# Routing inside the group loop, rows scattered early, shared expert by group: a ViT tower kernel on one core

## Chip, cores, metric

One Trainium2 chip, one core. The metric is the device time of one launch in microseconds. The kernel before was timed in three runs.

## What is computed

A vision tower of two layers: 64 sequences (B) of 17 tokens (S: a class token and 16 patches), 256 wide (E), fp32. Patches are tokenized, then come attention, a transformer feed-forward block with eight dense experts, a gated linear attention with routed memories, and last a mixture of eight experts (NE1) with the two best of each token, and a shared expert. The change bears on the last part:

```python
def _L1_ffn_ref(x, Wr, Wg, Wu, Wd, Sg, Su, Sd):
    xt = x.reshape(T, H)
    scores = jax.nn.softmax(xt @ Wr, axis=-1)
    topk_w, topk_idx = jax.lax.top_k(scores, TOP_K)
    topk_w = topk_w / (topk_w.sum(axis=-1, keepdims=True) + EPS)
    g = jax.nn.silu(jnp.einsum('th,ehd->etd', xt, Wg))
    u = jnp.einsum('th,ehd->etd', xt, Wu)
    out_all = jnp.einsum('etd,edh->eth', g * u, Wd)
    gathered = out_all[topk_idx, tok, :]
    out = jnp.sum(gathered * topk_w[..., None], axis=1).reshape(B, S, H)
    shared = jax.nn.silu(x @ Sg) * (x @ Su) @ Sd
    return out + shared
...
h = h + _L1_ffn_ref(_layernorm(h, axis=-1), L1_ffn_Wr, ...)
```

There are 1088 tokens. An expert is 512 wide inside (FF).

## The kernel before

**Phase 1** works by groups of seven sequences, 119 tokens (TOK) on the partitions; ten groups, the last of 17 tokens. A group goes through three parts: `begin` (tokenize, normalize, first projections), `front` (both attentions and the dense experts, summed on DVE one expert after another at L1096), `back` (the linear attention; its last steps are the output projection, a normalization, the router's product with w_r and the top two, which DVE leaves in `picked`, L1222 to L1225). The same three functions exist once for each engine. `all_groups` runs them by pairs of groups: in four iterations of a loop of two halves, back of one group and begin of its successor are interleaved with front of the other. The order inside an engine is set by a table, PLACES, with one number for each step of a part; `weave` takes the steps by their numbers. The normalization's root is taken on POOL (L891), between two DVE steps. At the end stand a half without a successor and the back of the last group alone. SP stores each group's normalized rows to DRAM (`x_d`, L372) and reads the expert weights as soon as space is free (L384).

**Phase 2** (`expert_phase`, from L1235) begins when all groups are done. ACT reloads all rows to SBUF (L1457), DVE makes the tables (weights, place of each row, expert of each tile; L1507 to L1549), and POOL scatters the rows, by choice and group, in 20 indirect DMAs (L1481) into `xs_d`, 24 tiles of 128 rows in which the rows of one expert stand together. Meanwhile five of nine tiles of the shared expert are worked on (FIRST = 5), then 24 routed tiles in a loop (UNROLL = 4), then the last four shared ones. All tiles go through one pipeline: SP loads 128 rows (`load`, L1289), PE turns them (L1351, L1352) and DVE copies them; PE makes gate and up (L1358, each of 512 columns); ACT and DVE make silu(gate) times up (L1425, 1430, 1432, 1436 and L1556, 1561, 1564); PE turns the result (L1365); ACT copies it (L1440); PE makes down (L1373); ACT copies y (L1445); SP stores it (`store`, L1293). PE's body of tile t is: gate of t+1, turn of the product of t, turn of the rows of t+2, up of t+1, down of t. `expert_of` (L1378) reads the offset of the tile's expert from a table into a PE register. On SP the load of tile t+3 stands ahead of the store of tile t:

```python
def load(t, u, src):
    sp.wait_ge(r_turned, t - 1)
    sp.dma_start(xs[u][:], src).then_inc(row_landed[u], 16)
def store(t, u, dst):
    sp.wait_ge(y_copied, t + 1)
    sp.dma_start(dst, y[u][:]).then_inc(y_stored[u], 16)
...
        load(t + 3, 1 - u, xs_d[bass.ds((i * UNROLL + (q + 3)) * 128, 128), :])
        store(t, u, y_d[bass.ds((i * UNROLL + q) * 128, 128), :])
```

After the last routed store POOL fetches two rows of `y_d` for each token (20 indirect DMAs, L1489). DVE adds them by their weights to `h_all` (L1586), and adds the shared expert's rows, which had been stored and loaded again (L1595, L1604). SP stores the output (L1337).

Of the kernel before, what the change touches and what calls it, by code (L numbers as in the profile page):

```python
# [22 lines left out]
E = 256  # L23
# [3 lines left out]
SEQS = 7  # L27
# [25 lines left out]
def pair_blocks(parts, at):  # L53

    out = []
    for steps in parts:
# [20 lines left out]
FULL = -(-B * S // 128)  # L77
EW = 2 * KC * FF + (FF // 128) * E
# [10 lines left out]
           ("wk", KC * MEM * 128), ("wv", KC * MEM * E), ("bgk", DECAYS), ("w_o", KC * E),  # L89
           ("norm_w", E), ("upto", TOK), ("same", TOK), ("seq9", 1), ("iota64", SLOT),  # L90
           ("window_m", MCOLS), ("window_s", DALL - DM),
           ("hsel", H1), ("bmask9", 3 * SEQS), ("bmask17", SEQS),
           ("w_r", KC * NE1)],
}
PACKS["route"] = [("turner", 128), ("tri", TOK), ("ones", TOK), ("eight", NE1), ("valid", GROUPS), ("step_g", NE1 * GROUPS), ("step_e", NE1),
                  ("fills", FULL), ("tile_no", TILES)]
# [3 lines left out]
ARENA = {"l0": WIDTH["l0"], "l0f": WIDTH["l0f"], "tok": WIDTH["tok"], "patches": 2 * FC * TOK, "area0": AREA,  # L100
         "l1": WIDTH["l1"]}
EARLY = sum(w for k, w in ARENA.items() if k != "l1") // EW
SHARED = B * S // 128 + (B * S % 128 > 0)
FIRST = 5
UNROLL = 4
assert TILES % UNROLL == 0


def view(ap, off, *dims):
# [9 lines left out]
        "begin": (174.6, 523.3, 606.3, 627.5, 761.8),  # L119
        "front": (-416.3, -403.5, -199.6, -146.5, -121, -114.9, -99.1, -66.2, -13.3, -10.8, 13.7, 67.6, 68.2, 125,  # L120
                  160.8, 163.1, 166.5, 167.5, 177.8, 178.1, 179, 234.6, 313.4, 421.9, 449, 463.9),
        "back": (-328, -242, -184.9, -133.5, -127.2, -108.4, -101.7, -97.6, -93.1, -40.1, -16.7, -9.5, -9.5, -0.5, 8.9,
                 30.2, 51.1, 82.5, 84.3, 100.4, 115.6, 127.8, 150.2, 161.9, 170.4, 177, 189.6, 276.5),
    },
    "act": {
        "begin": (254.5, 279.7),
        "front": (-378.3, -328.1, -215.2, -154, -121.5, -88.5, -27.6, 20.9, 38.5, 45.7, 49.8, 50.3, 57, 101.5, 128.3,
                  159.9, 163.3, 204.4),
        "back": (-361.9, -221.7, -137.2, -130.2, -98.1, -89.8, -67.4, -61.7, -50.5, -40.6, -6.5, 22.4, 27.1, 27.4,
                 27.4, 36.7, 39.9, 87.8, 144.8, 174.6, 176),  # L130
    },
    "pool": {
        "begin": (20.8,),
        "front": (-399.8, -326.5, -247.9, -106.8, 140.7, 180.9),
        "back": (-383.1, -298.1, -291, -291, -290, -278.7, -278.7, -254.6, -228, -64.8),
    },
    "dve": {
        "begin": (282.6, 367.1, 732, 839),
        "front": (-410.3, -337.1, -336.7, -330.4, -288.1, -270.2, -133.7, -71.8, -59.2, -26.8, -10.9, 9.5, 29.3, 48.4,
                  137.3, 226.9, 246, 254.9, 270.7, 462.1, 492.9, 608.4, 620.9, 626, 634.7, 855.8),  # L140
        "back": (-338.1, -297.6, -291.2, -287.2, -287.1, -269.6, -90.5, -62.8, -35.6, -21, 37.2, 114.2, 143.7, 240.3,
                 257.7, 374.8, 526.6, 610.7),
# [49 lines left out]
def all_groups(eng, name, begin, front, back, once=lambda: None):  # L192


    at = PLACES[name]
    b = lambda u, i: placed(at["begin"], begin(u, i))
    f = lambda u, i: placed(at["front"], front(u, i))
    k = lambda u, i: placed(at["back"], back(u, i))
    weave(b(0, 0))
    once()  # L200
    weave(f(0, 0), b(1, 0))
# [1550 lines left out]
```

## Time and profile before

| | us |
|---|---|
| three runs, median | 1012.72 |
| three runs, lowest and highest | 1003.16, 1014.68 |
| the profiled execution | 1007.44 |
| its span, first to last instruction | 1005.6 |
| mean granted clock of TensorE | 0.901 of 2.4 GHz |

The profile is of one execution. PE is busy for 852.4 us of the span (85%), DVE for 528.6, ACT for 371.0, POOL for 185.1. The page cuts the span into 40 slices; how busy an engine is differs by stage, so the windows by stage are to be read, and in a stage the wait that ends last. A row of the timeline is: start, duration, engine, line, operation, output <- input, shapes, number of instructions, and in brackets the engine's idle time before it and what ended that. SPq is SP's queue of DMA issues, PEldq PE's sequencer. An fp32 product is shown as two MATMULs or more. PEclk is the granted clock as a share of full speed.

### The profile page before, as it was taken

Reading aid. Unit: us, or ns where it says so; the run is one execution under the profiler, and the core shown is the slowest. Engines: PE = TensorE matmul, PEld = TensorE weight load, DVE = VectorE, ACT = ScalarE, POOL = GpSimd, SP = SyncE. Lnnn points to the kernel's source line nnn. Section 1 sums busy time; section 2 is a strip of 40 time slices with the busy share of each in tenths; the row PEclk is TensorE's granted clock in tenths of the full one; section 3 lists DMA queues with packets and bytes.
Section 4 is the critical chain, followed back from the end, with each engine's and each line's share of the span. In section 5 each row is a group of like instructions: output and inputs, shape, how many; then the busy total and the mean of one; then the engine's idle time right before and its main releaser. Section 6 shows DMA issues by size and latency. Waiting matters only on the chain. (4 is left out here: it accounts for less than half of the span.)

```text
span 1005.6 us, 17083 instructions
## 1 busy us (share of the span) xinstructions
PE 852.4 (85%) x6160; PEld 594.4 (59%) x6161; DVE 528.6 (53%) x1543; ACT 371.0 (37%) x1014; POOL 185.1 (18%) x227
## 2 busy tenths in 40 slices
PE   5688989879889879889889898898585679999991
PEld 4557747657667657577567477465262446666660
DVE  1356575664665655674655766545535224444444
ACT  1325425324335135145144163242121425555550
POOL 2002213103003013113012121021120700000044
PEclk8789999989889889999889999878796979999996
DMA  9600000000000000000100000000444611111134
GB/s 381 228 16 2 2 6 2 21 17 1 6 1 2 22 15 1 6 1 2 35 2 2 5 2 1 6 1 6 188 189 151 208 41 48 47 42 47 47 101 119
DMA packets 25225, 50.75 MB, mean 50 GB/s; under 512 B 4678, under 2 KB 21164, under 8 KB 23612
## 3 DMA queue, kind: packets, MB, share of 16 engines
q1 hardware_dynamic: 19724, 39.39, 11.1%
q0 software_dynamic: 3840, 4.49, 1.7%
q10 hardware_dynamic: 1584, 5.83, 1.6%
q8 instruction: 50, 0.82, 0.3%
q14 instruction: 27, 0.22, 0.1%
HBM read 37.64 MB, written 12.03 MB: 49 GB/s over the span
## 5 line engine op out<-in xcount | busy, mean ns | idle before, releaser
L1358 PE MATMUL ps<-arena,xsT 128*128 (+1 forms) x264 | 127.2, 606 | 0.2 <-DVE xsT L1519 0.2
L408 PE MATMUL ps<-arena,xT 128*119 128x256 f32 (+4 forms) x360 | 93.1, 384 | 26.2 <-ACT xT L715 15.4
L524 PE MATMUL ps<-arena,xT 128*119 128x512 f32 (+1 forms) x160 | 95.0, 727 | 0.0
L891 POOL TENSOR_TENSOR rstd<-ve,roots 119x1 f32<-119x1 f32 (+1 forms) x60 | 34.6, 576 | 315.0 <-DVE ve L965 315.0
L408 PEld LDWEIGHTS ps<-arena,xT 128*119 128x119 f32 (+1 forms) x360 | 59.3, 203 | 48.1 <-ACT xT L715 16.2
L715 ACT ACTIVATE xT<-ps 128x238 f32<-128x238 f32 x70 | 26.0, 371 | 125.5 <-PE ps L399 124.7
L1358 PEld LDWEIGHTS ps<-arena,xsT 128*128 128x128 f32 x264 | 48.8, 195 | 36.2 <-issue 34.6
L1045 DVE TENSOR_REDUCE mxh<-ps 119x4 f32<-119x476 f32 (+1 forms) x80 | 44.8, 602 | 46.8 <-PE ps L478 37.4
L1373 PE MATMUL ps<-arena,hmT 128*128 (+1 forms) x264 | 63.6, 384 | 0.7 <-ACT hmT L1440 0.7
L1373 PEld LDWEIGHTS ps<-arena,hmT 128*128 128x128 f32 x264 | 51.0, 193 | 22.2 <-issue 15.9
L751 ACT ACTIVATE area<-ps,mxh 119x119 f32<-119x119 f32 (+1 forms) x160 | 39.9, 354 | 47.1 <-DVE mxh L1045 47.1
L751 ACT ACTIVATE arena<-ps,mxh 119x119 f32<-119x119 f32 x160 | 42.5, 384 | 37.0 <-DVE mxh L1045 37.0
L1489 POOL DMA_INDIRECT token_rows<-expert_out,posu x20 | 22.5, 1123 | 164.9 <-DMA expert_out<-y 159.1
L524 PEld LDWEIGHTS ps<-arena,xT 128*119 128x119 f32 (+1 forms) x160 | 31.0, 211 | 33.5 <-issue 32.9
L1519 DVE COPY xsT<-ps 128x256 f32<-128x256 f32 x33 | 14.0, 425 | 63.3 <-PE ps L1352 63.3
L421 PE MATMUL ps<-xT,arena 128*128 128x119 f32 (+1 forms) x320 | 42.7, 288 | 5.2 <-ACT xT L715 5.2
L421 PEld LDWEIGHTS ps<-xT,arena 128*128 128x128 f32 x320 | 39.4, 200 | 12.6 <-ACT xT L715 7.6
L399 PE MATMUL ps<-pack_route,xn 119*128 119x119 f32 (+1 forms) x60 | 13.8, 318 | 35.2 <-DVE xn L969 35.2
L399 PEld LDWEIGHTS ps<-pack_route,xn 119*128 119x128 f32 (+1 forms) x60 | 9.0, 172 | 55.6 <-DVE xn L969 40.8
L1556 DVE SCALAR_TENSOR_TENSOR ex<-ps,ex 128x512 f32<-128x512 f32 x33 | 22.8, 691 | 35.3 <-ACT ex L1432 35.2
L1425 ACT ACTIVATE ex<-ps 128x512 f32<-128x512 f32 x33 | 19.7, 598 | 49.5 <-PE ps L1358 49.4
L1436 ACT ACTIVATE ex<-ex 128x512 f32<-128x512 f32 x33 | 20.8, 629 | 38.0 <-DVE ex L1556 38.0
(295 smaller groups left out, 1735.7 us busy)
## 6 DMA issues: line engine op xcount, KB each, us to landing
arena<-in_experts SPq DMA_DIRECT2D x6, 1536.0 KB, 14.7
arena<-in_experts ACTq DMA_DIRECT2D x3, 1536.0 KB, 15.2
arena<-in_l SPq DMA_DIRECT2D x1, 3882.0 KB, 27.1
arena<-in_patches SPq DMA_DIRECT2D x10, 357.0 KB, 3.1
expert_rows<-zeros SPq DMA_DIRECT2D x24, 128.0 KB, 4.9
xs<-expert_rows SPq DMA_DIRECT2D x24, 128.0 KB, 2.1
expert_out<-y SPq DMA_DIRECT2D x24, 128.0 KB, 1.7
arena<-in_l SPq DMA_DIRECT2D x1, 2789.0 KB, 12.4
```

The lines of the kernel that those rows point to most:

```text
L399: last = tp(PS[u][:, bank, c * TOK:c * TOK + tk], s, C["turner"][:tk, :tk])
L408: last = mm(PS[u][:tk, bank, lo:lo + n], xT[u][:, c * TOK:c * TOK + tk], w[:, c * n:(c + 1) * n], start=(c == 0), stop=(c == KC - 1))
L421: last = mm(PS[u][:, j // 2, (j % 2) * TOK:(j % 2) * TOK + tk], w, xT[u][:, (2 * k + c) * TOK:(2 * k + c) * TOK + tk], start=(c == 0), sto ...
L524: last = mm(PS[u][:tk, 1 + j % 3, :], xT[u][:, c * TOK:c * TOK + tk], C["w_exp0"][:, c * NE0 * E + j * 512:c * NE0 * E + (j + 1) * 512], s ...
L715: return A(xT[u][:, to * TOK:(to + 2) * TOK], PS[u][:, bank, 0:2 * TOK], ACT.Copy)
L751: last = A(dA[u][:tk, hd * TOK:hd * TOK + tk], PS[u][:tk, hd // 4, (hd % 4) * TOK:(hd % 4) * TOK + tk], ACT.Exp, scale=-1.0, bias=mxh[u][: ...
L891: G.tensor_tensor(rstd[u][:tk, :], ve[u][:tk, :], roots[:tk, 0:1], ALU.pow).then_inc(rstd_ready[half], 1)
L1045: V.tensor_reduce(mxh[u][:tk, 4 * b:4 * b + 4], view(PS[u][:tk, b, :], 0, [TOK, 4], [1, tk]), AX.X, ALU.min).then_inc(maxed, 1)
L1358: last = mm(PS[u][:, 1 + p, :], xsT[u][:, c * 128:(c + 1) * 128], view(arena[:], e_at + (p * KC + c) * FF, [1, FF]), start=(c == 0), stop= ...
L1373: last = mm(PS[u][:, 0, 256:512], hmT[u][:, c * 128:(c + 1) * 128], view(arena[:], e_at + 2 * KC * FF + c * E, [1, E]), start=(c == 0), st ...
L1489: G.indirect_dma_start(rows[:n, at:at + E], None, y_d, bass.IndirectOffsetOnAxis(posu[:n, k * GROUPS + g:k * GROUPS + g + 1], 0)).then_inc ...
L1556: STT(eg[u][:], PS[u][:, 1, :], 0.0, eg[u][:], ALU.min, ALU.subtract).then_inc(lowered, 1)
```

## The change

- The router becomes a part of its own, `route`, that `all_groups` weaves as a third strand beside back and front. It also finds each token's place in its expert: DVE marks the two choices (`chose`, `both`), PE counts them with two products of eight columns (with `tri` for the tokens ahead in the group, with `ones` for the whole group), and DVE adds the count so far (`held`), takes the row and writes it to `row_u`. POOL then copies the group's turned rows into `xT_all`, which stays on the chip, and scatters the group's rows in two indirect DMAs.
- `xs_d` is eight regions of 1152 rows, one for each expert, instead of 24 tiles back to back; eight DMAs zero it at the start (9.4 MB; before 24 of 128 KB). A tile's first row is now known only from a table, which SP reads with `value_load` before each load.
- `x_d`, its stores, the reload and the 20 scatters at the start of phase 2 are gone, as are the shared expert's store and reload.
- The shared expert works by group from `xT_all`, in transposed form (its inner result needs no turning): four groups in the last part of phase 1 (`shared`, woven with the back of the last group), two ahead of the routed tiles (LEAD_TILES) and four behind them.
- Phase 2 has no loop any more; SP's load runs two row tiles ahead.
- PLACES has new numbers, with sets of their own for the first, middle and last halves. The expert weights are loaded in three steps, from SP, and the last by ACT.

```diff
-FIRST = 5
-UNROLL = 4
+FREED = 2
+TAIL_TILES = 4
+LEAD_TILES = 2
...
     "pe": {
-        "begin": (174.6, 523.3, 606.3, 627.5, 761.8),
...
+        "shared": (558.1, 600.5, 633.9, 672.9, 679.8, 679.8, 801.8, 826.4, 842.4, 847, 850.4, 880.6),
...
-        weave(in_turn(k(0, i), b(0, i + 1)), f(1, i))
-        weave(in_turn(k(1, i), b(1, i + 1)), f(0, i + 1))
-    weave(k(0, PAIRS - 1), f(1, PAIRS - 1))
-    weave(k(1, PAIRS - 1))
+        weave(in_turn(k(0, i), b(0, i + 1)), f(1, i), r(0, i))
+        weave(in_turn(k(1, i), b(1, i + 1)), f(0, i + 1), r(1, i))
+    weave(k(0, PAIRS - 1, "back_mid"), f(1, PAIRS - 1, "front_last"), r(0, PAIRS - 1, "route_mid"))
+    weave(in_turn(k(1, PAIRS - 1, "back_last"), r(1, PAIRS - 1, "route_last")), placed(at["shared"], shared()))
...
-            for j in range(TILES):
-                sp.dma_start(xs_d[j * 128:(j + 1) * 128, :], zeros[:]).then_inc(cleared, 16)
...
+            for e in range(NE1):
+                sp.dma_start(xs_d[e * REGION:(e + 1) * REGION, :].rearrange("(p n) e -> p n e", p=128),
+                             view(zeros[:], 0, [0, FULL], [1, E])).then_inc(cleared, 16)
...
+            def shared():
...
+                for n in range(TAIL_TILES):
...
+                    if n >= 2:
+                        pe.wait_ge(sh_inner, n - 1)
...
+                    last.then_inc(sh_gated, 1)
...
+                    last.then_inc(sh_upped, 1)
...
+                    pe.wait_ge(sh_inner, n + 1)
...
+                    last.then_inc(sh_downed, 1)
...
-        def load(t, u, src):
-
-            sp.wait_ge(r_turned, t - 1)
-            sp.dma_start(xs[u][:], src).then_inc(row_landed[u], 16)
...
+        def load(j):
+            if j >= 2:
+                sp.wait_ge(r_turned, j - 1)
+            at = sp.value_load(tru[0:1, j:j + 1], min_val=0, max_val=NE1 * REGION - 128)
+            sp.dma_start(xs[j % 2][:], xs_d[bass.ds(at, 128), :]).then_inc(row_landed[j % 2], 16)
+
+        def store(j):
+            sp.wait_ge(y_copied, j + 1)
+            sp.dma_start(y_d[j * 128:(j + 1) * 128, :], y[j % 2][:]).then_inc(y_stored[j % 2], 16)
+
+        sp.wait_ge(tables, 1)
+        load(0)
+        load(1)
+        for j in range(TILES):
+            if j + 2 < TILES:
+                load(j + 2)
+            store(j)
...
-        for g in range(GROUPS):
-            act.dma_start(rows[:rows_of(g), g * E:(g + 1) * E], x_d[g * TOK:g * TOK + rows_of(g), :]).then_inc(x_back, 16)
...
-                G.indirect_dma_start(xs_d, bass.IndirectOffsetOnAxis(posu[:n, k * GROUPS + g:k * GROUPS + g + 1], 0),
-                                     rows[:n, g * E:(g + 1) * E], None).then_inc(scattered, 16)
```

The new part of DVE in the loop (cut):

```python
def route(u, i):
    yield
    dve.wait_ge(gate["b"], nth(i, 1, 2, u))
    mark(V.tensor_copy(lg[u][:tk, :], PS[u][:tk, 0, 0:NE1]))
    yield from top_two(own, u, tk, "b", nth(i, 1, 2, u), NE1, pr)
...
    TT(both[u][:tk, :], chose[u][:tk, 0:NE1], chose[u][:tk, NE1:2 * NE1], ALU.add).then_inc(chosen, 1)
...
    yield
    dve.wait_ge(counted_rows, nth(i, 0, 1, u))
    mark(TT(place[u][:tk, :], held[:tk, :], PS[u][:tk, 0, 16:16 + NE1], ALU.add))
...
    V.tensor_copy(row_u[u][:tk, :], row_f[u][:tk, :]).then_inc(placed_rows[u], 1)
```

**Where the order changes.** First SP in the routed tiles, before: a load of 128 rows into xs and a store of y, in the loop of four tiles.

```order
L1289 ISA [waits r_turned]
L1289 DMA xs0<-expert_rows 128x256
L1292 REGISTER_ALU
L1293 ISA [waits y_copied]
L1293 DMA expert_out<-y1 128x256
L1288 REGISTER_ALU
L1289 ISA [waits r_turned]
L1289 DMA xs1<-expert_rows 128x256
L1293 ISA [waits y_copied]
L1293 DMA expert_out<-y0 128x256
```

And in the change, where `tile_row_u` is the table of first rows:

```order
L1474 TENSOR_LOAD tile_row_u [waits r_turned]
L1474 ISA x2
L1475 ISA
L1475 DMA xs1<-expert_rows 128x256
L1479 DMA expert_out<-y1 128x256 [waits y_copied]
L1474 TENSOR_LOAD tile_row_u [waits r_turned]
L1474 ISA x2
L1475 ISA
L1475 DMA xs0<-expert_rows 128x256
```

The load ahead of the store of y1 goes to xs0, the rows of three tiles later, before; it goes to xs1, the rows of two tiles later, in the change, and a table read stands ahead of it.

Second, DVE in the first half of a loop iteration (the second is alike, with `arena`), where the group of `area` ends its sum over the experts, before (`picked` takes the other group's top two, `h` is the next group's tokens):

```order
L995 CAST ixf<-ix 119x2
L1224 ISA
L1224 COPY picked<-ixf 119x2
...
L1023 COPY h<-ps 119x256
L961 BN_STATS st<-h 119x6
L963 BN_AGGR mv<-st 119x2
L965 TENSOR_SCALAR ve<-mv 119x1
...
L969 TENSOR_SCALAR xn<-h,mv,rstd 119x256
...
L1096 SCALAR_TENSOR_TENSOR area<-ps,cw,area 119x256 x4
```

And in the change:

```order
L1132 CAST ixf<-ix 119x2
L1370 TENSOR_TENSOR chose<-pack_route,ixf 119x16
L1372 TENSOR_TENSOR both<-chose 119x8
...
L1234 SCALAR_TENSOR_TENSOR area<-ps,cw,area 119x256 x2
L1377 TENSOR_TENSOR place<-held,ps 119x8
L1379 TENSOR_TENSOR held<-held,ps 119x8
L1380 TENSOR_TENSOR chose<-chose,place 119x16
L1382 TENSOR_REDUCE row_f<-chose 119x2
...
L1387 CAST row_u<-row_f 119x2
...
L1234 SCALAR_TENSOR_TENSOR area<-ps,cw,area 119x256 x2
```

Two operations come in behind the top two, and seven between the last sums of the experts.

Third, PE at the end of phase 1, in the change alone (before, the same place ends with the product of w_r): from the output projection of the last group (L464, L473) to the second of the four shared groups (gate L778, up L786, down L794).

```order
L778 MATMUL ps<-xT_all,arena 128x119 x8
L786 MATMUL ps<-xT_all,arena 128x119 x8
L464 MATMUL ps<-pack_route,area 128x17 x2
L473 MATMUL ps<-arena,xT 17x256 x2
L464 MATMUL ps<-pack_route,xn 128x17 x2
L473 MATMUL ps<-arena,xT 17x8 x2
L762 MATMUL ps<-both,pack_route 17x8
L763 MATMUL ps<-both,pack_route 119x8
L794 MATMUL ps<-arena,v_mem 119x256 x4
L778 MATMUL ps<-xT_all,arena 128x119 x8
L786 MATMUL ps<-xT_all,arena 128x119 x8
L794 MATMUL ps<-arena,v_padded 119x256 x4
```

The first shared gate and up stand ahead of the last projection, the first down behind the last counts, and each later gate behind the down of the group before it.

## Rows read from the trace of the kernel before

**Rows 1.** Windows: busy per engine (instructions), PEclk, DMA share, GB/s.
```profile
415.00:559.00 144.00, 128.61 (x1084) 94.08 (x1083) 86.84 (x273) 53.37 (x164) 27.01 (x34) 0.93 0.03 8
764.60:811.00 46.40, 27.37 (x91) 15.92 (x92) 17.16 (x48) 14.56 (x26) 21.91 (x20) 0.79 0.62 203
818.00:963.00 145.00, 145.00 (x551) 91.02 (x550) 61.13 (x99) 80.86 (x150) 0.00 (x0) 1.00 0.15 45
```

**Rows 2.** Page, part 4: the chain that ended last, by line.
```profile
PE ps L1358 9%; PE ps L1373 5%; POOL expert_rows L1481 2%; POOL token_rows L1489 2%; PE ps L1365 1%; DMA token_rows<-expert_in 1%; DMA token_rows<-expert_out,posu 1%; ACTq L1457 0%; PE ps L1351 0%; DMA expert_rows<-token_rows,posu 0%; PE ps L1352 0%; DMA xs<-expert_rows 0%; DVE h_all L1586 0%; DMA expert_out<-y 0%; DVE h_all L1604 0%
```

**Rows 3.** Timeline, one routed tile: start, us, engine, line, out<-in.
```profile
829.15 1.88 PE L1358 MATMUL ps<-arena,xsT 128*128 x4
829.46 0.39 ACT L1445 ACTIVATE y<-ps 128x256 f32<-128x256 f32 x1 [0.56 <-PE ps L1373]
...
830.02 0.36 SPq L1293 DMA_DIRECT2D expert_out<-y  x1
...
830.64 0.35 SPq L1289 DMA_DIRECT2D xs<-expert_rows  x1
...
831.30 0.27 PE L1351 MATMUL ps<-pack_route,xs 128*128 128x128 f32 x1
...
833.24 1.89 PE L1373 MATMUL ps<-arena,hmT 128*128 x8
...
834.97 1.45 PE L1358 MATMUL ps<-arena,xsT 128*128 x3
```

**Rows 4.** L1378, min/median/max ns, first and last start.
```profile
L1378 PEldq TENSOR_LOAD <-teu x31: 297/304/497, 812.2 to 955.0; - x31
L1378 PEldq SEQ_ASSERT  x31: 18/18/28, 813.0 to 955.6; - x31
```

**Rows 5.** Timeline at the first routed row load, and L1289's landings.
```profile
808.49 1.08 SPq L1289 DMA_DIRECT2D xs<-expert_rows  x2
...
810.83 0.45 PE L1351 MATMUL ps<-pack_route,xs 128*128 128x128 f32 x1 [13.85 <-DMA xs<-expert_rows]
...
DMA to landing us min/median/max: 1.9/2.1/9.3
```

**Rows 6.** Timeline at a half's boundary in the loop.
```profile
498.68 1.01 DVE L1096 SCALAR_TENSOR_TENSOR arena<-ps,cw,arena 119x256 f32<-119x256 f32 x2 [1.56 <-PE ps L524]
...
499.24 2.04 PE L421 MATMUL ps<-xT,arena 128*128 128x119 f32 x16 [0.46 <-ACT xT L715]
...
504.93 0.54 POOL L891 TENSOR_TENSOR rstd<-ve,roots 119x1 f32<-119x1 f32 x1 [3.23 <-DVE ve L965]
```

**Rows 7.** Timeline, last half of the loop's groups (DVE).
```profile
705.86 0.17 DVE L1222 COPY lg<-ps 119x8 f32<-119x8 f32 x1 [2.66 <-PE ps L408]
...
710.63 0.98 DVE L1096 SCALAR_TENSOR_TENSOR area<-ps,cw,area 17x256 f32<-17x256 f32 x2 [1.05 <-PE ps L524]
```

**Rows 8.** Timeline, start of phase 2.
```profile
769.54 0.23 DVE L1524 COPY tot<-ps 119x80 f32<-119x80 f32 x1
...
772.91 0.60 ACT L1425 ACTIVATE ex<-ps 128x512 f32<-128x512 f32 x1 [9.91 <-PE ps L1358]
...
774.73 0.18 DVE L1549 CAST teu<-tef 119x25 int32<-119x25 f32 x1
...
777.04 0.69 DVE L1564 TENSOR_TENSOR hm<-ex,ps 128x512 f32<-128x512 f32 x1
...
805.45 1.08 POOL L1481 DMA_INDIRECT expert_rows<-token_rows,posu  x1 [0.30 <-issue]
...
811.29 2.77 PE L1358 MATMUL ps<-arena,xsT 128*128 128x512 f32 x3
```

**Rows 9.** Timeline, the end.
```profile
999.50 1.75 DVE L1604 TENSOR_TENSOR h_all<-h_all,shared_rows 119x256 f32<-119x256 f32 x5
```

**Rows 10.** Windows in which PE waits most, columns as in rows 1.
```profile
752.00:758.00 6.00, 2.24 (x9) 0.73 (x6) 2.13 (x6) 0.37 (x1) 1.12 (x1) 0.79 0.00 0
794.00:800.00 6.00, 2.99 (x12) 1.64 (x10) 0.73 (x2) 2.62 (x5) 4.48 (x6) 0.98 0.41 104
```

More of the change, by code:

```diff
@@ L118 @@
     "pe": {
-        "begin": (174.6, 523.3, 606.3, 627.5, 761.8),
[L120 to L123, printed above, removed]
+        "begin_first": (182.9, 548, 550.8, 579, 612.2),
@@ L136 @@
+        "route_last": (60.3,),
+        "shared": (),
     },
     "dve": {
[L138 to L142, printed above, removed]
+        "begin_first": (549.6, 570.1, 662.1, 665.5),
@@ L143 @@
+        "route_last": (484.2, 484.2, 484.2),
+        "shared": (688.6, 728.3, 830, 830.8, 854.8, 886.3, 889.8, 939.9, 951.4, 974.7, 994.9, 1025.7),
     },
@@ L278, in tower_kernel @@
         ms, mse, rs4 = (two(n, [128, 4]) for n in ("ms", "mse", "rs4"))
+        chose, both, place = two("chose", [128, 2 * NE1]), two("both", [128, NE1]), two("place", [128, NE1])
+        row_f, row_u = two("row_f", [128, 2]), two("row_u", [128, 2], U32)
         U = [pack["area0"], area]
@@ L699, in once @@
                 last.then_inc(fused, 1)
-            all_groups(pe, "pe", begin, front, back, once)
+            all_groups(pe, "pe", begin, front, back, route, shared, once)
         @block.scalar
@@ L866, in once @@
                 A(wgk[:, 1024:GATES * KC * 128], PS[1][:, 2, 0:GATES * KC * 128 - 1024], ACT.Copy).then_inc(fuse_copied, 1)
-            all_groups(act, "act", begin, front, back, once)
+            all_groups(act, "act", begin, front, back, route, shared, once)
         @block.gpsimd
@@ L1219, in back, with route @@
                 normalize(u, tk, "b", h, xn)
+                own.end()
+            def route(u, i):
+                tk = tokens(u, i)
+                own = Steps(dve, own_r)
+                mark, wait = own.mark, own.wait
                 yield
@@ L1282, in expert_phase, with is_shared, shared_until, inner_of @@
+    def is_shared(t):
+        return 0 <= t < ALL and TILE[t][0] == "shared"
+    def shared_until(t):
+        return sum(is_shared(n) for n in range(t + 1))
+    def inner_of(t, buf):
+        if routed(t):
+            return buf
+        return view(buf, 0, [TOK, BANKS], [1, rows_of(TILE[t][1])])
     block = ctx.enter_context(nc.Block())
@@ L1566, in step @@
[L1566 to L1580 removed]
+        link(V.tensor_reduce(tef[T, :], view(past[T], 0, [NE1, TILES], [1, NE1]), AX.X, ALU.add))
@@ L1599, in _ @@
-        for g in range(EARLY_G, GROUPS):
-            last = weigh(g)
-        link(last)
-        dve.wait_ge(shared_back[1], (GROUPS - EARLY_G) * 16)
-        for g in range(EARLY_G, GROUPS):
-            TT(h_all[:rows_of(g), g, :], h_all[:rows_of(g), g, :], shr[:rows_of(g), g * E:(g + 1) * E], ALU.add).then_inc(summed, 1)
+            add(1).then_inc(summed, 1)
+        for t in (0, 1):
+            if routed(t):
+                copy_rows(t)
+        lower(0)
+        products(0)
+        weighed = 0
@@ new lines, in _ @@
+        for t in range(ALL):
+            if routed(t + 2):
+                copy_rows(t + 2)
+            if t + 1 < ALL:
+                lower(t + 1)
+                products(t + 1)
+            if is_shared(t):
+                add_shared(t)
+            if t == LEAD_TILES + 4:
+                weights_and_places()
+            if t == ALL - 1:
+                dve.wait_ge(y_added, shared_until(t))
+            while weighed < GROUPS and (t == ALL - 1 or weighed < 2 * (t - END)):
+                weigh(weighed)
+                weighed += 1
```

716 lines of the change are left out of this document (407 added, 309 removed).

## The prediction

> **What bounds the kernel now.** I read the windows by stage first, then the chain of waits, then single tiles on the timeline. The windows [rows 1] show three different kernels. In the loop over the groups PE is busy for 128.61 of 144 us. In the first 46.4 us of phase 2 it is busy for only 27.37, while rows are reloaded and scattered. Through the routed tiles it is busy for 145.00 of 145.00 us at clock 1.00: nothing waits there but PE's own queue. The chain that ended last [rows 2] agrees: its largest pieces are the up and down products L1358 and L1373, then the 20 scatters L1481 and 20 fetches L1489 on POOL. One routed tile on the timeline [rows 3] runs from 829.15 to 834.97, 5.82 us, and the row load that SP issues at 830.64, behind the store of 830.02, is for a tile whose rows PE turns one whole tile later (831.30 plus 5.82). So the load of before has some 6.5 us in hand and is never seen.
>
> The change takes work out of the stage where PE waits, and it touches the stage where PE never waits. The second is where I expect it to be decided.
>
> **Routed tiles: the term that decides.** Now the load of row tile j+2 stands on SP right behind the store of tile j-1, and PE turns those rows in the very next tile body. From the end of a down (829.15): the copy y starts at 829.46 and takes 0.39; the store is issued at 830.02 and takes 0.36, so SP is free at 830.38 [rows 3]. SP has then to read the tile's row number from a table, which no SP row of before does. PE does it for the expert's offset: from the start of the load to the assertion behind it 0.8 us at the first (812.2 to 813.0) and 0.6 at the last (955.0 to 955.6) [rows 4]; I take 0.65, nearer to the steady one. The row load is issued at 831.03. From issue to the turn that waited for it took 808.49 to 810.83, 2.34 us [rows 5]. So PE could turn at 833.37, and it arrives at 831.30 [rows 3]. The stall is 2.07 us, and 5.82 becomes 7.89. It falls on tiles 3 to 23, since the loads of 0, 1 and 2 come before any store: 21 x 2.07 = **+43.5**. Nothing behind it is late: DVE's copy of the turned rows (one wait later than before, with lower and products queued behind it) and ACT's y still have a whole tile.
>
> Bounds: if SP reads the table while the store still waits, the load follows the store at once (830.38), and with the shortest landing, 1.9 [rows 5], PE turns at 832.28: 0.98 a tile, +21. With the 0.8 read, and the next DMA issue delayed by the 0.35 that one issue takes [rows 3], it is 2.57 a tile, +54. I take 43.5, because the same queue, one tile earlier, gives all its pieces. A gain here is excluded: PE has no gap to fill [rows 1].
>
> What the row of the table read shows is 0.304 us for the instruction itself [rows 4]. The Trainium skill, "DMA: Bandwidth & Descriptors", section "Latency and other measured facts", gives a tensor_load a floor of about 600 ns. By that page each read would cost 0.3 more, 21 x 0.3 = 6 more in all (an estimate from the page), and the time would be 1062; on PE no run here agrees with that floor, and for SP none shows it.
>
> **The loop.** Router and top-two leave the back part and become the route part, with the same operations and nine small ones on DVE for the place in the expert's region. A small DVE operation with its link costs about 0.256: 21 operations from 769.54 to the end of the one at 774.73, 5.37 us [rows 8]. DVE waits 1.56 for PE before the third pair of products at a half's boundary [rows 6]; the seven operations from place to row_u (7 x 0.256 = 1.79) now stand there and outlast the wait by 0.23, and chose and both (0.51) stand ahead of it: 0.74 a half, 8 halves, **+6.0**. If the wait covers all, 0; if nothing does, 9 x 0.256 x 8 = 18. POOL gets a copy and two scatters a group, 2 x (1.08 + 0.30) [rows 8] and under a microsecond for the copy, about 3.5; the next root on POOL had 3.23 of idle time before it [rows 6], so they fit or miss by 0.3. PE's two products more are eight columns each and lie in its waits.
>
> **Last half.** Here the eight sums of the 17-token front stand behind the router's operations. The router's copy of before waits until 705.86, two sums are already done by then, and the last pair ends at 710.63 + 0.98 [rows 7]. Now all eight come after the top-two and chose (12 operations, 3.1 us from 705.86), and seven route operations (1.8) stand between the second and the third: 705.86 + 3.1 + 1.8 + 8 x 0.49 = 714.7, against 711.6. **+3.0**; between 0 and 5.
>
> **From the last group to the second routed tile.** Before: phase 2 begins at 764.6 [rows 1], the last scatter is issued at 805.45, the rows' load at 808.49 [rows 5], and the first routed up starts at 811.29 [rows 8]. All that goes: x reload, 20 scatters, stores. But four shared groups now stand in its place, one after another. PE's order is gate, up, down, and the next gate only after the down. Eight gate products of 119 columns take 2.04 [rows 6]; the chain from a gate to the products is 4.8 for 512 columns (772.91 to 777.73) [rows 8], so about 4.75 for 476 with the hop from PE; the down is taken as the routed one, 833.24 to 834.97 [rows 3], about 1.75. That is 8.65 a group with PE waiting nearly half of it. The first down waits for the last group's counts: 764.6, plus 4.1 for a gate and an up put before the last projection, plus 0.6, so 769.3 and ends at 771.0. Three more groups: 797.0. The last sum and the change of block: 798.2. Fourteen table operations (3.6): 801.9. Read and landing (0.65 + 2.34): 804.9. Meanwhile PE does the two lead groups: gate and up of the first (4.1), gate of the second (2.0), the turn at 805.1, up of the second (2.0), down of the first (1.75). The first routed gate starts at about 809, against 811.29. I take **-1.5** of these -2.3, since each of eleven waits on the way may slip a little. So the removal of 46 us of poor use is paid back by serial shared groups. Bounds: -14 if the three groups behind the first overlapped by half (26/2 = 13, and the 1.5), +10 if PE ran them at half clock (5.8 of each 8.65 is PE's, and some of it doubles).
>
> **Start and end.** The zero writes grow from 3.1 to 9.4 MB but queue behind the weights: **-0.5** to +1. At the end the 1.75 of shared sums behind the last fetch [rows 9] goes, and the four last shared groups lie under the fetches: **-2.0**, between -3 and +3.
>
> **Sum.** The profiled execution took 1007.4. +43.5 +6.0 +3.0 -1.5 -0.5 -2.0 = +48.5, so **1056**. That execution lies 5.3 below the median 1012.7; against the median the change is +4.3%. A measurement of this kernel tells about 1% from no change.
>
> **Rivals.**
> The load is hidden (chance 0.08). If SP issues the load early enough, or PE's wait falls on something already late, 43.5 goes: 1012.5, no change. For it: SP is idle most of a tile. Against it: the order on SP leaves no way past the waiting store.
>
> The loop reaches PE's limit (0.05), the side that is faster. The order tables are new; if they let PE run through, an iteration of 144 falls by up to 15.4 [rows 1]. Four iterations give 62 instead of the 6 lost: 1056 - 6 - 62 = 988. It beats the loads when an iteration loses more than 12. For it: PE's idle time is there. Against it: it sits where PE waits for a normalization, through DVE and POOL, and these rows keep their order.
>
> PE's clock falls (0.07). The stretch from 794 to 800, in which PE waits for half of the time, stands at 0.98, and the one from 752 to 758, with longer waits, at 0.79 [rows 10]. The stalled tiles wait 2.07 of 7.89 us, so I price them by the first, at 2.4 GHz. At 1.2 a tile takes 11.6 and the stall vanishes into it; if half of the 21 did so, 10.5 x 3.7 = +39: 1095. [...]
>
> **How the numbers follow.** My forecast has 0.80, the three rivals 0.08, 0.05 and 0.07. The forecast's own range is the loads' 21 to 54 with the loop's 0 to 18 and the window's -14 to +10, not all at one end together: 1028 to 1080. It leaves out the fast rivals and the clock, 0.2. Faster by over 1%: 0.06 (the loop, and a little of the window). Within 1%: 0.08. Slower: 0.86.
>
> **What would show it.** Right: PE busy near 74% in the routed stage, idle time before the row turns put down to the row load, 2 us each, 21 times, at clock near 1.00; the load issued about 0.65 behind the store; a loop period near 145; phase 1 ending near 798 and the first routed up near 809. Wrong: routed tiles still 5.8 apart; or stalls over 3 us, a table read far dearer than on PE; or a loop period under 132.

## The result and the profile after

The changed kernel takes 1047.86 us (median of four runs, 1039.51 to 1049.54) against 1012.05 (1003.16 to 1014.68): 1.0365 times as long, 95% interval 1.0317 to 1.0412. The forecast was 1056, range 1028 to 1080. The profiled execution took 1048.07, span 1046.2; that of before has span 1005.6, so there are 40.6 us to find.

The windows by stage of the changed kernel, columns as in [rows 1]:

```profile
0.00:138.50 138.50, 107.17 (x823) 78.72 (x823) 59.07 (x157) 42.61 (x129) 21.65 (x39) 0.84 0.43 159
138.50:708.50 570.00, 496.23 (x4367) 363.38 (x4368) 364.16 (x1154) 207.38 (x649) 133.07 (x160) 0.95 0.04 11
780.00:814.00 34.00, 25.00 (x128) 21.45 (x128) 7.36 (x14) 7.10 (x12) 1.09 (x1) 0.80 0.01 2
862.00:996.00 134.00, 108.25 (x396) 64.99 (x395) 46.35 (x88) 58.45 (x108) 0.00 (x0) 1.00 0.12 36
```

The last line answers to the last of [rows 1]. There PE had no gap in 145 us; here it is busy for 108.25 of 134 (81%), still at clock 1.00. The third line is the end of phase 1, four shared groups one after another. It has no counterpart before. The same windows of the kernel before, up to its first sum into `h_all` and through the loop:

```profile
0.00:127.20 127.20, 99.75 (x823) 74.96 (x824) 56.97 (x157) 42.74 (x129) 21.14 (x38) 0.88 0.33 124
127.20:697.60 570.40, 509.27 (x4329) 370.70 (x4330) 338.60 (x1082) 207.41 (x648) 108.09 (x136) 0.92 0.03 7
```

The loop is as long as before. DVE is busy for 25.6 us more in it, PE for 13.0 less at a higher clock. The start is 11.3 us longer.

The chain that ended last, by line (page of the changed kernel, part 4), answers to [rows 2]:

```profile
PE ps L1510 5%; PE ps L1537 4%; DMA xs<-expert_rows 4%; POOL token_rows L1636 2%; PE ps L1517 1%; SPq L1474 1%; ACT y L1608 1%; PE ps L1502 1%; SPq L1479 1%; DMA token_rows<-expert_out,posu 0%; PE ps L1545 0%; PE ps L1503 0%; DVE h_all L1719 0%; DMA expert_out<-y 0%; SPq L1475 0%
```

The scatters of phase 2 have gone from it, the fetches (now L1636) stay. The row load stands third with 4%, and with it come SP's table read, load and store (L1474, L1475, L1479) and the copy y; before, none of these held up a routed tile behind the first. One routed tile on the timeline of the changed kernel answers to [rows 3]:

```profile
869.41 1.88 PE L1510 MATMUL ps<-arena,xsT 128*128 x4
869.61 0.38 ACT L1608 ACTIVATE y<-ps 128x256 f32<-128x256 f32 x1 [1.76 <-PE ps L1537]
...
870.02 0.33 SPq L1479 DMA_DIRECT2D expert_out<-y  x1
...
871.10 0.33 SPq L1475 DMA_DIRECT2D xs<-expert_rows  x1
...
873.05 0.33 PE L1502 MATMUL ps<-pack_route,xs 128*128 128x128 f32 x1 [1.32 <-DMA xs<-expert_rows]
...
876.77 0.59 PE L1510 MATMUL ps<-arena,xsT 128*128 x1
```

The tile lasts 7.36 us (869.41 to 876.77; 7.46 is usual) where it lasted 5.82. The order is the predicted one: y, store, load, turn. PE stands still at the turn. The waits of all routed tiles together (us in total, times, longest):

```profile
PE ps L1502 <- DMA xs<-expert_rows: 30.6, 21, 2.0
```

These are 21 waits, as forecast, of 1.46 each on average. Cutting both profiled executions at the same five events, I get:

| stage | before | after | difference | forecast |
|---|---|---|---|---|
| start, to the first sum into `h_all` | 127.2 | 138.5 | +11.3 | -0.5 |
| loop, eight halves | 570.4 | 569.9 | -0.5 | +6.0 |
| last half | 60.6 | 61.0 | +0.4 | +3.0 |
| last group's sum to first routed y | 71.2 | 68.0 | -3.2 | -1.5 |
| first to last routed y | 133.8 | 170.4 | +36.6 | +43.5 |
| last routed y to the end | 42.4 | 38.3 | -4.1 | -2.0 |

### The profile page after: what moved, and what is told of

It reads as the page before. It is cut to its first block and busy times, and to the rows that moved or that the text cites. A ratio compares the mean times of both kernels' runs of the same rounds, so it can differ in the third digit from the quotient of the medians.

```text
span 1046.2 us, 17391 instructions
## 1 busy us (share of the span) xinstructions
PE 855.8 (82%) x6398; PEld 613.2 (59%) x6398; DVE 553.1 (53%) x1626; ACT 363.0 (35%) x1000; POOL 194.1 (19%) x238
## 5 line engine op out<-in xcount | busy, mean ns | idle before, releaser
L473 PE MATMUL ps<-arena,xT 128*119 128x256 f32 (+4 forms) x360 | 89.9, 375 | 25.1 <-ACT xT L820 14.6
L1510 PE MATMUL ps<-arena,xsT 128*128 x192 | 91.4, 599 | 0.0
L473 PEld LDWEIGHTS ps<-arena,xT 128*119 128x119 f32 (+1 forms) x360 | 57.2, 196 | 47.5 <-ACT xT L820 15.5
L590 PE MATMUL ps<-arena,xT 128*119 128x512 f32 (+1 forms) x160 | 84.4, 655 | 0.2 <-DVE area L1234 0.2
L1017 POOL TENSOR_TENSOR rstd<-ve,roots 119x1 f32<-119x1 f32 (+1 forms) x60 | 35.1, 585 | 257.9 <-DVE ve L1102 257.6
L1636 POOL DMA_INDIRECT token_rows<-expert_out,posu x20 | 22.5, 1123 | 235.6 <-DMA expert_out<-y 229.8
L1510 PEld LDWEIGHTS ps<-arena,xsT 128*128 128x128 f32 x192 | 34.8, 191 | 24.4 <-issue 23.2
L1537 PEld LDWEIGHTS ps<-arena,hmT 128*128 128x128 f32 x192 | 37.0, 193 | 15.5 <-issue 11.6
L1537 PE MATMUL ps<-arena,hmT 128*128 x192 | 46.0, 383 | 0.0
L590 PEld LDWEIGHTS ps<-arena,xT 128*119 128x119 f32 (+1 forms) x160 | 26.9, 188 | 28.3 <-issue 27.9
L464 PE MATMUL ps<-pack_route,xn 119*128 119x119 f32 (+1 forms) x40 | 9.1, 315 | 34.6 <-DVE xn L1106 34.5
L1071 POOL TENSOR_TENSOR rs<-mse,roots 119x4 f32<-119x4 f32 (+1 forms) x10 | 10.6, 1056 | 131.3 <-DVE mse L1342 131.3
L1585 ACT ACTIVATE ex<-ps 128x512 f32<-128x512 f32 (+2 forms) x30 | 17.4, 580 | 50.2 <-PE ps L1510 33.7
L1502 PE MATMUL ps<-pack_route,xs 128*128 128x128 f32 x24 | 7.7, 321 | 30.6 <-DMA xs<-expert_rows 30.6
L464 PEld LDWEIGHTS ps<-pack_route,xn 119*128 119x128 f32 (+1 forms) x40 | 5.6, 168 | 46.1 <-DVE xn L1106 41.3
```

The source lines that it names most:

```text
L473: last = mm(PS[u][:tk, bank, 0:n], xT[u][:, (at + c) * TOK:(at + c) * TOK + tk], w[:, c * n:(c + 1) * n], start=(c == 0), stop=(c == KC - 1))
L590: last = mm(PS[u][:tk, 1 + j % 3, :], xT[u][:, c * TOK:c * TOK + tk], C["w_exp0"][:, c * NE0 * E + j * 512:c * NE0 * E + (j + 1) * 512], s ...
L1017: G.tensor_tensor(rstd[u][:tk, :], ve[u][:tk, :], roots[:tk, 0:1], ALU.pow).then_inc(rstd_ready[half], 1)
L1502: tp(PS[u][:, 0, 0:128], xs[j % 2][:, 0:128], C["turner"])
L1510: last = mm(PS[u][:, 1 + p, :], xsT[u][:, c * 128:(c + 1) * 128], view(arena[:], e_at + (p * KC + c) * FF, [1, FF]), start=(c == 0), stop= ...
L1537: last = mm(PS[u][:, 0, 256:512], hmT[u][:, c * 128:(c + 1) * 128], view(arena[:], e_at + 2 * KC * FF + c * E, [1, E]), start=(c == 0), st ...
```

## The experiments

### e1: the loads of the changed kernel ahead of the stores

```diff
         load(1)
+        load(2)
         for j in range(TILES):
-            if j + 2 < TILES:
-                load(j + 2)
+            if j + 3 < TILES:
+                load(j + 3)
             store(j)
```

> The change, with SP's row load one tile further ahead (load of j+3 ahead of the store of j, as before the change). Theory (the load behind the store is what PE waits for): the 21 waits of 1.4 to 2.0 us before the row turns go, routed tiles are 5.82 us apart again, about 30 us less, 1018 us. Rival (DVE's copy of the rows, or the table read itself, holds the tile): tiles stay near 7.4 us apart and the time near 1048.

1008.5 us (1006.03 to 1014.47, ten runs), 0.9985 of before (0.9955 to 1.0015): the whole loss is gone, 39 us where I had expected 30. Of these 35 lie in the routed stage and 4 in the start, which the edit does not touch. On the timeline the load is where it was, just behind a store, but it is now one tile further ahead:

```profile
870.52 0.33 SPq L1479 DMA_DIRECT2D expert_out<-y  x1
871.60 0.33 SPq L1475 DMA_DIRECT2D xs<-expert_rows  x1
...
872.07 0.27 PE L1503 MATMUL ps<-pack_route,xs 128*128 128x128 f32 x1
...
877.89 0.27 PE L1503 MATMUL ps<-pack_route,xs 128*128 128x128 f32 x1
```

The rows requested at 871.60 are turned at 877.89, not at 872.07. PE has no wait at the turn, and the tile period is 5.82 again. The stage from first to last y falls from 170.4 to 135.3, against 133.8 before; most of the 1.5 left is one tile of 7.64, in which PE waits 1.56 for DVE's copy of the turned rows. This is what would remain of the change if SP's queue had been ordered by need.

### e2: only the read of the table moved ahead of the store

```diff
             if j + 2 < TILES:
-                load(j + 2)
+                load(j + 2, at)
+            if j + 3 < TILES:
+                at = read(j + 3)
             store(j)
```

> The change, with the table read of the next row load moved ahead of the store, the load itself still behind the store. Theory (the read costs about 0.75 us of the 1.08 from store to load, and its place behind the store puts it on the path): the load follows the store by about 0.4 us, the wait falls from 1.42 to about 0.7 a tile, 21 x 0.7 = 15 us less, 1033 us. Rival (SP reads ahead while the store waits, and 1.08 is the address or the queue): no change, 1048.

1031.5 us (1030.03 to 1032.34), 1.0214 of before (1.0164 to 1.0264), 16 below the changed kernel. Of the 17.4 between the profiled spans 12.8 lie in the routed stage and 4.5 in the start, which the edit does not touch. A tile of it:

```profile
902.70 0.38 ACT L1613 ACTIVATE y<-ps 128x256 f32<-128x256 f32 x1 [1.51 <-PE ps L1542]
903.11 0.33 SPq L1481 DMA_DIRECT2D expert_out<-y  x1
903.62 0.33 SPq L1477 DMA_DIRECT2D xs<-expert_rows  x1
...
905.80 0.33 PE L1507 MATMUL ps<-pack_route,xs 128*128 128x128 f32 x1 [0.99 <-DMA xs<-expert_rows]
```

Store to load is 0.51, and 1.08 in the changed kernel: the read costs 0.57 on SP. The tile shortens by about 0.5 (period 6.96 against 7.46). The other 1.1 a tile is the place behind the store itself.

### e3: the kernel before with its load behind the store

```diff
-                load(t + 3, 1 - u, xs_d[...])
                 store(t, u, y_d[...])
+                load(t + 3, 1 - u, xs_d[...])
```

> The kernel before, with the store of a tile ahead of the row load in the loop of the routed tiles: 20 loads stand behind the store of the tile just done, with no table read. Theory: PE waits about 1 us a tile (store 0.61 after the down, load 0.62 later, 1.95 to the turn, less the 2.15 that PE needs to come there): 20 x 1.0 = 20 us more, 1032 us. Rival (the unrolled phase 2 of the change, not SP's order, makes the wait): no change, 1012.

1038.39 us (1033.57 to 1046.2), 1.0266 (1.0211 to 1.032). Without anything else of the change, and with no table read in front of the load, the same wait appears, 20 times, one for each load that was moved. A tile of it:

```profile
875.43 0.34 SPq L1293 DMA_DIRECT2D expert_out<-y  x1
876.04 0.34 SPq L1289 DMA_DIRECT2D xs<-expert_rows  x1
878.18 0.30 PE L1351 MATMUL ps<-pack_route,xs 128*128 128x128 f32 x1 [1.30 <-DMA xs<-expert_rows]
```

Its waits, columns as above:

```profile
PE ps L1351 <- DMA xs<-expert_rows: 24.5, 20, 1.4
```

Tiles take 7.1 to 7.3 us, 1.4 more than before. I had expected 1.0. The stage from first to last routed y grows from 133.8 to 162.5. So the order on SP alone, without a table read, makes 28.8 us of loss, where the change had 36.6.

### e4: the serial shared groups interleaved

```diff
+                gate(0)
                 for n in range(TAIL_TILES):
                     ...
                     product(n, 1, 1)
+                    if n + 1 < TAIL_TILES:
+                        yield
+                        gate(n + 1)
                     yield
                     pe.wait_ge(sh_inner, n + 1)
```

On DVE the gate's first operation of group n+1 moves ahead of the sum of group n likewise.

> The change, with the four shared groups at the end of phase 1 overlapped: the gate of the next group ahead of the down of this one, on PE and DVE. Theory (a group costs 10.0 us because PE waits for the chain from gate to product): a group costs PE's 5.9 us, three groups 12 us less, 1036 us. Rival (the serial groups are covered by the last rows' scatter and table, or half clock takes what overlap gives): under 4 us.

1025.22 us (1022.94 to 1027.81), 1.0151 (1.0099 to 1.0204): 22.6 below the changed kernel, where I had expected 12. In the profile the stage from the last group's sum to the first y falls from 68.0 to 52.0. PE in the changed kernel, end of phase 1:

```profile
783.82 2.57 PE L778 MATMUL ps<-xT_all,arena 128*128 128x119 f32 x16
786.22 1.95 PE L786 MATMUL ps<-xT_all,arena 128*128 128x119 f32 x16
791.07 2.94 PE L794 MATMUL ps<-arena,v_padded 128*119 128x256 f32 x8 [2.89 <-DVE v_padded L1401]
793.80 2.69 PE L778 MATMUL ps<-xT_all,arena 128*128 128x119 f32 x16
```

PE in e4:

```profile
778.50 3.73 PE L771 MATMUL ps<-xT_all,arena 128*128 128x119 f32 x32
782.06 1.89 PE L799 MATMUL ps<-arena,v_padded 128*119 128x256 f32 x8
783.79 3.73 PE L771 MATMUL ps<-xT_all,arena 128*128 128x119 f32 x32
```

The window of e4 over these groups:

```profile
776.00:794.00 18.00, 16.83 (x112) 15.23 (x112) 6.86 (x12) 6.96 (x12) 0.80 (x1) 0.96 0.02 3
```

A serial group takes 10.0 us, an interleaved one 5.3. Two things come back at once. The wait of 2.89 is filled with the next gate, and the down and gate that follow it run in 1.89 and about 1.9 where they took 2.9 and 2.7: the clock is 0.96 against 0.80. The first I had priced; the second I had not. The stage gives 16 of the 22.5 us between the profiled spans (1046.2 and 1023.7). Of the rest, 4.3 lie in the start and 1.9 in the routed stage, which the edit does not touch; the section on the start comes back to this.

### e5: both, and e9, the same kernel on another chip

Both kernels are the changed one with the edits of e1 and e4 together.

> Both mends of the change together: row loads one tile further ahead, and the four shared groups of phase 1 overlapped. Theory (two separate losses, 35 us in the routed tiles and 16 between the last group and the first routed gate): they add, 1008.5 - 16 = 992 us, below the 1012 of the kernel before. Rival (one hides the other, as when the first routed rows come late anyway): 1005 us or more.

> The kernel of e5_load_and_shared unchanged, on the same chip as e8_zeros_late, to see the scatter of the start and of the time: 993 within 3 us (990 to 996), below 0.99 of the kernel before; the first sum into h_all between 131 and 138 us if the start's scatter belongs to the program, near 127 if it belonged to the day's chip.

993.07 us (989.73 to 998.13), 0.9861 of before (0.9821 to 0.9901), and 995.92 (992.46 to 998.06), 0.9869 (0.9824 to 0.9913). The two repairs add up: in e5's profile the routed stage is 135.3, as in e1, and the stage ahead of the first y 51.8, near e4's 52.0. The kernel beats both given ones.

### e7: the route operations made longer

Five small DVE operations of the route part are issued twice or three times: eight repeats, about 1.7 us a group more, which write the same values again.

```diff
+                mark(TT(place[u][:tk, :], held[:tk, :], PS[u][:tk, 0, 16:16 + NE1], ALU.add))
+                wait()
...
+                mark(V.tensor_copy(row_u[u][:tk, :], row_f[u][:tk, :]))
+                wait()
```

> The change, with eight of the small DVE operations of the route part issued once or twice more with the same result (about 1.7 us more of DVE in every group). Forecast's step (what does not fit into DVE's wait for PE is on the path): the loop of eight halves grows by 1.7 less the 0.62 that is left of the wait, 8 to 14 us, about 1058. Rival (DVE has slack there, since the groups' path leads through PE and the normalizations elsewhere): under 3 us, 1048.

1055.66 us (1055.14 to 1058.66), 1.0474 (1.0423 to 1.0524). Its start came 5.9 us sooner than in the changed kernel's profile, so the time shows less than the loop does. The loop answers to the second window above:

```profile
132.70:715.30 582.60, 502.09 (x4367) 366.14 (x4368) 373.01 (x1218) 207.90 (x649) 134.02 (x160) 0.94 0.04 11
```

It grows from 569.9 to 582.6, 1.6 for each of eight halves: nearly every nanosecond added there is paid. The last half, which has the same repeats, grows from 61.0 to 62.4. So the route's place on DVE has no cover left, though in the changed kernel the loop did not grow.

### The start: e6 and e8, then e10 and e11

The order tables moved one thing in the start that I had not priced. The patch products of the second group (L497, L499) stood ahead of the first group's dense expert products (L590) and now stand behind the first twelve. PE in the changed kernel:

```profile
64.65 2.06 PE L473 MATMUL ps<-arena,xT 128*119 128x256 f32 x4 [0.64 <-DVE xT L1189]
69.50 0.66 PE L464 MATMUL ps<-pack_route,xa 119*128 119x119 f32 x2 [2.79 <-DVE xa L1114]
...
71.50 7.19 PE L590 MATMUL ps<-arena,xT 128*119 128x512 f32 x12
78.62 0.69 PE L497 MATMUL ps<-arena 1*119 1x256 f32 x2
79.24 2.85 PE L499 MATMUL ps<-arena 128*119 128x256 f32 x12
...
92.58 0.42 PE L464 MATMUL ps<-pack_route,xn 119*128 119x119 f32 x2 [1.72 <-DVE xn L1106]
```

A wait of 2.79 for DVE is bare. Behind it the dense products take 7.19 us, and the patch products follow on the chain. From 60 to 80 us the granted clock is 0.62 here; it was 1.00 before. e6 is e5 with the products put back:

```diff
-        "begin_first": (182.9, 548, 550.8, 579, 612.2),
+        "begin_first": (90, 548, 550.8, 579, 612.2),
```

> As the run before it, with the patch products of the second group put back on PE ahead of the first group's dense experts, where they stood before the change. Theory (the start is 5 to 7 us longer because these 3.5 us of products moved from a wait of PE to the path, and PE falls to half clock in that wait): the first sum into h_all comes 4 to 6 us earlier, 987 us. Rival (the larger zero writes or the clock's own scatter make the start longer): no change, 992.

990.24 us (988.41 to 996.81), 0.9823 (0.9781 to 0.9864). That was no clear answer: its first sum came at 133.2, against 131.6 in e5. So I tried the other suspect, the zero writes, which keep the DMA engines busy from 40 to 58 us, in e8, which is e5 with this:

```diff
             sp.wait_ge(pool_ready, 1)
+            for u in UU:
+                sp.wait_ge(tok_used[u], 1)
             for e in range(NE1):
                 sp.dma_start(xs_d[...], view(zeros[:], ...))
```

> The start is what my forecast missed most: to the first sum into h_all the changed kernel and its variants took 131.6 to 138.5 us in seven profiles, before 127.2 and 131.9 in two. Here the kernel of e5_load_and_shared (serial groups interleaved, loads ahead) gets its eight zero writes behind the reads of the first two groups' patches (about 75 us) instead of ahead of the loop, where they keep the DMA engines busy from 40 to 58 us. Theory A, the 6.3 MB of zero writes more are what delays the start: the first sum comes at 128 or sooner and the time is some 4 us below e5's, about 989. Theory B, the delay is the scatter of the granted clock between 20 and 80 us and no DMA work matters there: 993 within 3 us, first sum between 131 and 138. Theory C, the writes collide with the patch load of the next pair there: first sum unchanged, loop longer, 995 to 1000.

993.72 us (990.44 to 998.17), 0.9858 (0.9813 to 0.9903). The writes went elsewhere (two windows of e8; the first had DMA share 0.96 in e5, the second 0.01) and the first sum still came at 131.4:

```profile
40.00:60.00 20.00, 14.80 (x126) 11.78 (x126) 6.63 (x14) 6.89 (x23) 0.24 (x1) 0.74 0.00 1
...
80.00:100.00 20.00, 17.25 (x184) 14.04 (x182) 14.46 (x48) 10.55 (x35) 3.84 (x6) 1.00 1.04 342
```

The zero writes are out. I then measured the stretch that the products lie in, from the first row above (L473) to the next group's turn (the last row), and ran the one-number edit on the changed kernel alone (e10) and the e6 kernel again (e11).

> The changed kernel with one thing undone: the seven patch products of the second group (L497 and L499) back ahead of the first group's dense expert products, where they stood before. From the dense block's router projection (L473, behind the patch wait) to the next group's turn the traces show 21.9 us in before (59.86 to 81.78), 27.0 with the products moved (58.61 to 85.64) and 25.5 in e6_begin_early, where they are back but PE ran that stretch at the lower clock (its L499 run took 4.73 us where before took 2.86). Theory A, the place of the products costs about 5 us at the start: the stretch is 22 us when the clock is up and at most 25.5 when not, the time 3 to 5 us below the changed kernel, 1043 to 1045, and below 1.034 of before. Theory B, the difference is the clock alone: the stretch 27 on average, 1047.9 within 2.5 us.

> The kernel of e6_begin_early unchanged (products back, shared groups interleaved, loads ahead), a second profile and six more times. Theory A: 990 within 2 us, 3 to 5 below the 993 to 996 of the same kernel with the products moved, and the stretch from the router projection to the next turn 22 us if the clock is up in it. Theory B: 993 to 996.

PE in e10:

```profile
60.68 1.13 PE L473 MATMUL ps<-arena,xT 128*119 128x256 f32 x4 [0.64 <-DVE xT L1189]
61.73 0.69 PE L497 MATMUL ps<-arena 1*119 1x256 f32 x2
62.35 2.85 PE L499 MATMUL ps<-arena 128*119 128x256 f32 x12
65.04 0.37 PE L464 MATMUL ps<-pack_route,xa 119*128 119x119 f32 x2
...
66.36 5.39 PE L590 MATMUL ps<-arena,xT 128*119 128x512 f32 x12
...
82.85 0.42 PE L464 MATMUL ps<-pack_route,xn 119*128 119x119 f32 x2 [1.72 <-DVE xn L1106]
```

The wait of 2.79 is covered, the dense products take 5.39 (clock 0.99 from 60 to 80 us), and the stretch is 22.17 us. It is 22.17 in e11 too (60.60 to 82.77) and 21.92 in before and in e3. With the products moved it was 26.96 to 27.93 in eight profiles. Only e6 fell between, at 25.5: there L499 ran at the lower clock and took 4.73. So the moved products cost 5 us in this stretch. Up to the first sum less of that is left: from the end of the stretch to the sum it is 45.9 to 46.0 us in all eight profiles with the products moved, and 47.0, 47.1 and 48.6 in the three with them back.

The times agree in size, less sharply. e10 took 1039.81 us (1037.96 to 1045.6), 8 below the changed kernel, whose range (1039.51 to 1049.54) overlaps with this one. Its ratio of 1.0355 (1.0273 to 1.0438) does not go below the 1.034 that I had asked for, because the runs of before beside it scattered from 995.8 to 1016.89. e11 took 989.61 (986.7 to 992.95), 0.9842 (0.9763 to 0.9921). Twelve runs with the products back have medians of 990.2 and 989.6, eighteen with them moved 993.1, 993.7 and 995.9. The stretch is shown; that the 3 to 6 us of the whole come from it is likely but not shown, as the intervals overlap.

## Why the prediction was right, and where not

**The deciding step held.** The forecast's mechanism was that the load of tile j+2 stands behind the store of tile j-1 and PE then waits in 21 tiles. e3 makes that loss in the kernel before, e1 removes it from the changed one. The waits are 21, all put down to the row load, and the clock is 1.00 in all tiles but one.

**Its size was too high: +43.5 against +36.6**, of which 35.1 are the load's alone (170.4 less e1's 135.3). Three pieces of the 2.07 a tile were too long. Landing and hop from issue to turn were taken as 2.34 from the first load, which had two issues in its row; here it is 1.95 (871.10 to 873.05). The copy y starts 0.20 after the last matmul's modelled end where I had 0.31, and the store follows the copy's start by 0.41 where I had 0.56. The table read was a little too short: "I take 0.65" for the gap, and store's end to load was 0.75. One tile was worse than the rest. From 844.89 to 854.66 it took 9.77, with the load 1.53 behind the store:

```profile
849.05 0.33 PE L1502 MATMUL ps<-pack_route,xs 128*128 128x128 f32 x1 [2.04 <-DMA xs<-expert_rows]
849.32 2.97 PE L1510 MATMUL ps<-arena,xsT 128*128 x4
```

The wait is 2.04, and the up products behind it take 2.97 where 1.88 is usual, because the granted clock fell there (windows, columns as above):

```profile
849.00:851.00 2.00, 1.95 (x5) 0.99 (x6) 1.02 (x2) 0.42 (x1) 0.00 (x0) 0.74 0.00 0
851.00:853.00 2.00, 2.00 (x5) 1.05 (x4) 1.36 (x2) 0.20 (x1) 0.00 (x0) 0.50 0.00 0
```

No other of the 21 did that. Why this one load came later behind its store stays open.

On the table read, what the runs show is 0.57 between e2's store-to-load gap and the changed kernel's, more than the 0.304 of the row in [rows 4]. The instruction's own row on SP is as short as PE's (min/median/max ns):

```profile
L1474 SPq TENSOR_LOAD <-tile_row_u x24: 262/268/474, 818.4 to 989.7; - x24
```

So the row shows less than the queue pays. The Trainium skill, "DMA: Bandwidth & Descriptors", section "Latency and other measured facts", gives a tensor_load a floor of about 600 ns; the 0.57 lies close to it, and neither engine's row does. The 1062 that I made of that figure was wrongly worked out: it put 0.3 a read on top of a sum that had 0.65 a read in it already.

**The loop: +6.0 against -0.5.** The step that the seven operations "outlast the wait by 0.23, and chose and both (0.51) stand ahead of it" treated the new operations as an addition to an unchanged order. e7 shows that such operations do cost there, 1.6 a half for 1.7 added. So something else of the change gave the time back. The windows show PE's work in the loop falling from 509.27 to 496.23 us busy at a clock of 0.95 instead of 0.92, which fits the new order tables leaving PE at the high clock for longer. That is argued from two windows and was not tried; a kernel with the old places of all other parts would be needed. The -0.5 itself is no firmer than some 4 us: the same loop took 574.5 us in e3, whose edit lies behind it.

**The last half, +3.0 against +0.4**, lay near its lower bound of 0. No run was made for it, and where e7's repeats stand in it too, it grew by 1.4.

**The window: -1.5 against -3.2, right by cancelling.** I read "the first routed up starts at 811.29"; the L1358 there is the up of a shared tile, and the first routed product of before comes at 817.5. That made the old path 6 us too short. On the other side the serial groups, "8.65 a group" (its terms 2.04, 4.75 and 1.75 add up to 8.54), took 10.0, because PE ran them at clock 0.80 (the down 2.94, the gate 2.69). The bound "-14 if the three groups behind the first overlapped by half" is what e4 got, and 2 more. The end of phase 1 that I put near 798 was at 814.7; of these 16.7 us 11.2 had come up by the last group's sum already:

```profile
804.02 0.42 DVE L1404 TENSOR_TENSOR h_all<-h_all,ps 119x256 f32<-119x256 f32 x1 [2.90 <-PE ps L794]
813.97 0.42 DVE L1404 TENSOR_TENSOR h_all<-h_all,ps 119x256 f32<-119x256 f32 x1 [2.76 <-PE ps L794]
...
819.43 4.33 SPq L1475 DMA_DIRECT2D xs<-expert_rows  x3
...
826.03 1.88 PE L1510 MATMUL ps<-arena,xsT 128*128 x4
```

The two sums are 9.95 apart: four such groups and the first down at 780.26 (11 us behind the last group's sum, as forecast) give the 814. This answers to [rows 8]: the rows' load is issued at 819.43, not at 808.49.

**The start: -0.5 against +11.3, the worst step.** I priced only the zero writes, and e8 shows no cost of theirs in either place. The moved patch products cost 6.0 in this profile (27.93 - 21.92) and 5 in most. Most of the rest lies ahead of them (64.65 against 59.86), where PE's program is the same in eight profiles and comes to this point between 58.45 and 64.65 us. The profiled run of the changed kernel is the slowest of these. Its clock from 20 to 40 us was 0.59 where e8's was 0.91. That part looks like scatter and no cost of the change: the kernel before came to the same point at 59.86 in one profile and at 63.34 in e3's.

**The end, -2.0 against -4.1:** the sums [rows 9] and the four last shared groups went as forecast; I did not follow the other 2.

**The rivals.** The load is not hidden (21 waits). The loop did not reach PE's limit. PE's clock fell in one of the 21 tiles, the one with the wait of 2.04, nearly the 2.07 that I had forecast for each. In the 134 us behind it the clock is 1.00, with a wait of some 1.4 in every 7.4. Whether waits as long as the forecast ones would have brought the clock down more often was not tried; in e4 one of 1.96 us did not. The Trainium skill, "TensorE: Matmul & The Clock Gate", section "HAM oscillation — how this bites in real kernels", tells of a kernel that fell to the lower clock in every tile, where the DMA wait of about 3 to 5 us was longer than the tile's products of about 2 us. Here the wait is the shorter part, and no run shows that case; the 2.9 us waits of the serial groups, beside some 7 us of products, stand in a stretch at 0.80.

So the total was 8 us high: the loads were 7 too dear, the loop, last half and end together 11 too dear, the window 2 too dear, and the start 12 too cheap. That it came this close is in part luck: the forecast had no step for what lengthened the start, and that offset more than half of the 20 us that were too dear.

## What to carry to other kernels

Where a queue holds a store that waits for this tile's result, whatever stands behind it is as late as that result. Count, for every load, the distance in tiles from its place in the queue to its use, and not only whether a buffer is free; one tile of distance was worth 35 us here, at no cost. When a serial tail replaces a poorly used stage, interleave it from the start, since PE paid for the 2.9 us waits of this one twice, once idle and once in the clock behind them; and when an order table is rewritten, compare the order at the start as well as in the steady loop.

## What the runs showed of the hardware

- Waits of 1.3 to 1.6 us, one in every 7.4 us, left the granted clock at 1.00 for 134 us. One wait of 2.04 us was followed by a clock of 0.50 (851 to 853 us); one of 1.96 us in e4 was not. Waits of 2.89 us, and 3.83 us for the first, in groups of 10 us stood with a clock of 0.80, and the eight products of a down took 2.67 to 3.77 us instead of 1.89.
- A table read on SP cost 0.57 us between two DMA issues, where the instruction's own row shows 0.268 on SP and 0.304 on PE's sequencer.
- The same program on PE had clock 0.59 to 0.91 between 20 and 40 us, and reached the same instruction up to 6.2 us apart (58.45 to 64.65). A difference of that size at the start says nothing of an edit unless the stretch with the edit is cut out of it.
- 6.3 MB more of zero writes, at 0.96 of the DMA engines' time from 40 to 60 us, made no difference that could be seen between there and behind 80 us.
